# A latent-attention loop whose steps begin with transposes and value products instead of scores

## The chip, the cores and the metric

One core of one Trainium2 chip runs the whole kernel. Times are device microseconds (us). The engines named below are TensorE (PE; PEld are its weight loads), VectorE (DVE), ScalarE (ACT), GpSimd (POOL) and SyncE (SP), which starts transfers. Each engine takes its instructions strictly in the order in which they are written; between engines only semaphores hold one back for another. A change of about 0.3% is the least that these measurements can tell from none.

## The reference, cut to what matters

The kernel computes a small tower on 2 x 1024 tokens of width 128: an embedding by n-gram hashes, a retention layer, a mixture of experts, an attention layer and, last, a latent attention layer. Only this last layer is touched. Its core, for each of the 2 batches, 8 groups g of 16 heads h and 100 latents l:

```
qk  = einsum('bsghd,blgd->bghsl', q, kc) * DQK ** -0.5
att = softmax(qk, axis=-1)
z   = einsum('bghsl,blgd->bsghd', att, vc)          # then flattened to 16384 columns
zn  = l2norm(z) * wz_g1
h1  = silu(zn @ wz_w1 + wz_b1)
```

The queries are never made: for each head the query weights are first multiplied into the latents' keys (`wk`), and the norm's gain, the latents' values and `wz_w1` into one matrix (`share`). So a head costs scores `x @ wk`, a softmax, its transposition, `attT @ vc` for the sum of squares that the norm needs, and `attT @ share` for the output.

## The kernel before, in words

The latent loop stands in `latent` and runs from about 1310 us to 3005 us of the span. Heads are taken in fives (`q`, 26 of them in a batch, the last of three heads), tokens in blocks of 512 (`c`, two in a batch). A step `n` is one head `j` of one five on one block: 512 steps in all, ten for a five, five for each block. Every engine has its own loop over `n`, and the order of the calls in it is the order of its instructions.

What is done once a tile (128 tokens by five heads of 100 latents, 416 tiles):
- `score(k)` on PE (L2222): three matmuls of 500 columns into one of the two banks of `ps_s`. The scores of tile k wait until the bank of tile k-2 was read (`shifted`).
- `shift(k)` on DVE: maximum (L1905) and subtraction (L1910).
- `exponentials(k)` on ACT (L2092), then `total(k)` on DVE (L1917, L1919), one tile late, and `weight(k)` on POOL (L1860) and `copy_last(k)` on ACT (L2101), which make the weights `att`.

The four tiles of a block are scored 8, 7, 5 and 4 steps ahead of the block's first step. So in a block the steps with j = 0, 1, 2, 3 have one tile each and the step with j = 4 has none.

What is done once a step (head):
- `turn(n)` on PE (L2251): four transposes of `att` into `ps_t`, the only bank for them. It waits for `attT_ready` of head n-1, that is, until that bank was read.
- `high(n)` on ACT (L2111) and `low(n)` on DVE (L1925) copy `ps_t` as a rounded value and its remainder into `attT`. `low` waits for `high`, and raises `attT_ready`.
- `reduce_heads(n)` on PE (L2283): three matmuls, the value products, into `ps_z`, the only bank for them. It waits for `attT_ready` of head n and for `squared` of head n-1.
- `square(n)` on ACT (L2118) reads `ps_z` and raises `squared`; `add_squares` on POOL (L1873) sums.
- `add(n)` on PE (L2272): six matmuls of 512 columns, the output products, into `ps_h`. There is none for j = 4, since the fifth head is packed into spare rows of the other four.

What is done once a five: `make_wk` on PE (L2229) at the step with j = 4 of the second block, then `high_wk` on ACT and `low_wk` on DVE (L2125, L1938); `make_share` in three pieces (L2238, then L2132 on ACT and L1944 on DVE): two heads at j = 3 and two at j = 4 of the first block, one at j = 3 of the second; `scale_wq`, `mean_wq` and `centre_wq` on POOL and DVE.

ScalarE's loop is not edited. Its order in a step is what the two edited loops meet:

```
for n in range(-LEAD, END):
    if n in wk_at:
        high_wk(wk_at[n], spare_bank(n))
    if n in share_at:
        high_share(*share_at[n], spare_bank(n))
    if 0 <= n + 1 < K:
        high(n + 1)
    ...
    for k in scored(n)[-1:]:
        exponentials(k)
    if 0 <= n < K:
        square(n)
    for k in finished(n)[-1:]:
        copy_last(k)
```

## Time and profile before

| what | value |
|---|---|
| time, median of 3 runs | 3001.16 us (2992.91 to 3001.7) |
| span of the profiled execution | 3028.8 us |
| PE busy over the span | 2763.4 us, 91% |
| DVE busy | 2304.7 us, 76% |
| POOL busy | 2066.4 us, 68% |
| ACT busy | 1750.5 us, 58% |
| PE's share of the chain that ended last | 47% |

The profiled execution has no time of its own beside its span; that span is 27.6 us above the median of the timed runs. A profile's table counts an engine as busy while an instruction of it runs; with matmuls, whose ends are modelled, short gaps between them are counted in. A window view gives the same for a stretch, with the clock that TensorE was granted (1.00 is 2.4 GHz, 0.50 is 1.2 GHz). A timeline lists instructions by start, merged where the same kind follows itself; in brackets stands how long the engine was idle before it and who ended that.

### The profile page before, as it was taken

The page shows a single profiled execution, that of the slowest core. Times are in us where ns is not written, and L with a number is a line of the kernel's source. Part 1 is how long each engine was busy: PE and PEld are TensorE (multiplying, and loading weights), DVE is VectorE, ACT ScalarE, POOL GpSimd, SP SyncE. Part 2 cuts the span into 40 slices and gives each one's busy share as a digit, 9 for nine tenths or more (in the row PEclk, how much of TensorE's full clock was granted, in tenths as well). Part 3 has the DMA queues.
Part 4 walks back from the last instruction along what each step waited for, and adds up shares of the span by engine and source line. Part 5 has one row for each costly group of instructions (what it writes and reads, how often), then busy time and mean ns, then how long its engine had stood idle before and what let it go on. Part 6 is the DMA issues. An engine that isn't in the chain of part 4 may idle for free.

```text
span 3028.8 us, 44705 instructions
## 1 busy us (share of the span) xinstructions
PE 2763.4 (91%) x14694; PEld 2254.7 (74%) x14726; DVE 2304.7 (76%) x4021; ACT 1750.5 (58%) x3390; POOL 2066.4 (68%) x1503
## 2 busy tenths in 40 slices
PE   1698887888999999689999999999999999999998
PEld 1366665776888888568888888888777787788886
DVE  1599888436666666578888888888888888888885
ACT  0498877335666666346665655665555555566553
POOL 7199876105777777347777777777777777677773
PEclk7799999798999999899999999999999999999998
DMA  2011000000000000100111101111010101111100
GB/s 83 15 24 27 22 22 8 29 29 1 1 1 1 1 1 1 64 32 33 35 46 35 45 32 35 46 35 43 33 34 32 46 32 35 39 45 35 38 27 8
DMA packets 44691, 87.00 MB, mean 29 GB/s; under 512 B 10676, under 2 KB 24780, under 8 KB 43824
## 3 DMA queue, kind: packets, MB, share of 16 engines
q1 hardware_dynamic: 42928, 81.00, 8.3%
q0 software_dynamic: 1536, 3.15, 0.4%
q8 instruction: 121, 1.98, 0.3%
q14 instruction: 106, 0.87, 0.1%
HBM read 64.44 MB, written 1.05 MB: 22 GB/s over the span
## 4 chain that ended last, share of the span: by engine, by line
PE 47%; DVE 5%; issue 3%; POOL 1%; ACT 1%; POOLq 0%; ACTq 0%; DVEq 0%
PE lat_ps_h L2272 17%; PE lat_ps_z L2283 10%; PE lat_ps_s L2222 8%; PE lat_ps_t L2251 7%; PE lat_ps_s L2238 3%; PE lat_ps_s L2229 2%; POOL lat_zz L1873 1%; DVE latm_attT L1925 1%; DVE latm_sc L1910 1%; DVE latm_top L1905 1%; DVE latm_tot L1917 1%; DVE lat_wq_sum L1930 0%; DVE lat_share L1944 0%; ACT lat_zsq L2118 0%; ACT lat_share L2132 0%
## 5 line engine op out<-in xcount | busy, mean ns | idle before, releaser
L1860 POOL TENSOR_TENSOR latm_att<-latm_sc,latm_tot 128x500 f32<-128x500 f32 (+1 forms) x416 | 421.5, 1013 | 433.1 <-DVE latm_tot L1919 422.3
L2272 PE MATMUL lat_ps_h<-latm_attT,lat_share 125*128 125x512 f32 (+1 forms) x2472 | 682.8, 408 | 22.3 <-DVE latm_attT L1925 19.0
L1873 POOL TENSOR_TENSOR lat_zz<-lat_zz,lat_zsq 128x512 f32<-128x512 f32 x507 | 657.0, 1296 | 20.4 <-ACT lat_zsq L2118 13.0
L2111 ACT CAST latm_attT<-lat_ps_t 125x512 fp32r<-125x512 f32 (+1 forms) x512 | 301.8, 589 | 618.4 <-PE lat_ps_t L2251 618.4
L2272 PEld LDWEIGHTS lat_ps_h<-latm_attT,lat_share 125*128 125x128 f32 (+1 forms) x2472 | 460.2, 189 | 150.4 <-DVE latm_attT L1925 45.6
L2283 PE MATMUL lat_ps_z<-latm_attT,lat_vc 100*128 100x512 f32 x1536 | 483.9, 423 | 0.2 <-ACT lat_zsq L2118 0.2
L1067 POOL TENSOR_SCALAR mha_probs<-mha_probs,mha_inv 128x1024 f32<-128x1024 f32 x128 | 364.7, 2850 | 112.3 <-DVE mha_inv L1288 112.3
L1925 DVE TENSOR_TENSOR latm_attT<-lat_ps_t,latm_attT 125x512 fp32r<-125x512 f32 (+1 forms) x512 | 347.9, 680 | 102.9 <-ACT latm_attT L2111 102.5
L2222 PE MATMUL lat_ps_s<-lat_wk,lat_xr 128*128 128x500 f32 (+1 forms) x1248 | 350.3, 389 | 11.7 <-PEq L97 4.8
L371 POOL TENSOR_TENSOR ret_probs<-ret_probs,ret_shared 128x1024 f32<-128x1024 f32 x128 | 306.5, 2428 | 46.7 <-ACT ret_probs L587 46.7
L2251 PEld LDWEIGHTS lat_ps_t<-ident,latm_att 128*125 128x125 f32 (+1 forms) x2048 | 283.4, 174 | 64.1 <-POOL latm_att L1860 16.7
L2251 PE MATMUL lat_ps_t<-ident,latm_att 128*125 128x128 f32 (+1 forms) x2048 | 313.9, 275 | 1.8 <-DVE latm_attT L1925 1.7
L2118 ACT ACTIVATE lat_zsq<-lat_ps_z 128x512 f32<-128x512 f32 x512 | 302.6, 591 | 14.3 <-PE lat_ps_z L2283 4.7
L1910 DVE TENSOR_TENSOR latm_sc<-lat_ps_s,latm_top 128x500 f32<-128x500 f32 (+1 forms) x416 | 278.8, 670 | 14.3
L1905 DVE TENSOR_REDUCE latm_top<-lat_ps_s 128x5 f32<-128x500 f32 (+1 forms) x416 | 277.1, 666 | 15.6 <-PE lat_ps_s L2222 3.9
L2222 PEld LDWEIGHTS lat_ps_s<-lat_wk,lat_xr 128*128 128x128 f32 x1248 | 235.1, 190 | 68.2 <-issue 6.8
L2092 ACT ACTIVATE latm_sc<-latm_sc 128x500 f32<-128x500 f32 (+1 forms) x416 | 256.6, 618 | 48.5 <-DVE latm_sc L1910 48.5
L1917 DVE TENSOR_REDUCE latm_tot<-latm_sc 128x5 f32<-128x500 f32 (+1 forms) x416 | 272.8, 656 | 1.5 <-ACT latm_sc L2092 1.5
L2283 PEld LDWEIGHTS lat_ps_z<-latm_attT,lat_vc 100*128 100x128 f32 x1536 | 251.2, 190 | 22.6 <-ACT lat_zsq L2118 0.4
L1295 DVE TENSOR_TENSOR mha_probsT<-mha_psT,mha_probsT 128x512 fp32r<-128x512 f32 x256 | 164.6, 684 | 95.7 <-ACT mha_probsT L1222 95.7
L1222 ACT CAST mha_probsT<-mha_psT 128x512 fp32r<-128x512 f32 x256 | 138.0, 590 | 155.3 <-PE mha_psT L1135 154.2
L1119 PE MATMUL mha_psS<-mha_keys,mha_xr 128*128 128x512 f32 x768 | 209.1, 407 | 1.2 <-ACT mha_probs L1213 1.2
(375 smaller groups left out, 4783.4 us busy)
## 6 DMA issues: line engine op xcount, KB each, us to landing
lat_w_in<-in_w_fives SPq DMA_DIRECT2D x52, 640.0 KB, 4.2
lat_wq_in<-in_wq_fives SPq DMA_DIRECT2D x52, 320.0 KB, 2.9
lat_share<-lat_share SPq DMA_DIRECT2D x200, 50.0 KB
ret_qk_head<-ret_qk_parts SPq DMA_DIRECT2D x256, 32.0 KB, 2.0
moe_w<-in_W SPq DMA_DIRECT2D x2, 1024.0 KB, 5.4
ret_xpos<-in_xpos_q SPq DMA_DIRECT2D x1, 1024.0 KB
ret_xpos<-in_xpos_k SPq DMA_DIRECT2D x1, 1024.0 KB
latw_wkv<-in_Wkv SPq DMA_DIRECT2D x1, 1024.0 KB
```

What stands on the lines that cost most here:

```text
L371: nc.gpsimd.tensor_tensor(probs[:, k % 4].rearrange("p (j s) -> p j s", j=TB), probs[:, k % 4].rearrange("p (j s) -> p j s", j=TB), decay[ ...
L1067: nc.gpsimd.tensor_scalar(probs[:, step % 4], probs[:, step % 4], inv[:, step % TB:step % TB + 1], None, ALU.mult).then_inc(s["normed"], 1)
L1860: nc.gpsimd.tensor_tensor(att[:, k % SLOTS].rearrange("p (j l) -> p j l", j=QH)[:, 0:n, 0:L], sc[:, u, 0:n * L].rearrange("p (j l) -> p j ...
L1873: nc.gpsimd.tensor_tensor(dst, dst, zsq[:, n % 2], ALU.add).then_inc(s["zz_added"], 1)
L1905: e.tensor_reduce(top[:, k % 2, 0:n], src, AX.X, ALU.max).then_inc(s["topped"], 1)
L1910: e.tensor_tensor(sc[:, k % 3, 0:n * L].rearrange("p (j l) -> p j l", j=n), src, top[:, k % 2, 0:n].unsqueeze(2).to_broadcast([P, n, L]), ...
L1917: e.tensor_reduce(tot[:, u, 0:n], sc[:, u, 0:n * L].rearrange("p (j l) -> p j l", j=n), AX.X, ALU.add).then_inc(s["summed"], 1)
L1925: e.tensor_tensor(attT[0:w, n % 2, 1], ps_t[0:w, :], attT[0:w, n % 2, 0].bitcast(F32), ALU.subtract).then_inc(s["attT_ready"], 1)
L2222: mm = e.matmul(ps_s[:, k % 2, cols], xr[:, x_part, tile * P:(tile + 1) * P], wk[:, q % 2, w_part, cols], start=(i == 0), stop=(i == 2))
L2251: mm = e.transpose(ps_t[0:w, i * P:(i + 1) * P], att[:, (k + i) % SLOTS, j * ROWS:j * ROWS + w], ident[:])
L2272: mm = e.matmul(ps_h[:, f, c, :], share[0:w, q % 2, w_part, cols], attT[0:w, n % 2, a_part], start=(n % NS in (0, QH) and (a_part, w_part) ...
L2283: mm = e.matmul(ps_z[:], vc[:, v_part, group(q, j)], attT[0:L, n % 2, a_part], start=(i == 0), stop=(i == 2))
```

## The change

Two loops are written in another order; no instruction's operands change, and ScalarE, GpSimd and SyncE keep their order.

```diff
@@ VectorE's loop
                 for n in range(-LEAD, END):
+                    if 0 <= n + 1 < K:
+                        low(n + 1)
                     for k in scored(n)[:-1]:
                         shift(k)
                         total(k - 1)
...
                     for k in finished(n)[-1:]:
                         total(k)
-                    if 0 <= n + 1 < K:
-                        low(n + 1)
                     if n - 2 in wq_at:
                         mean_wq(wq_at[n - 2])
@@ TensorE's loop
                 for n in range(-LEAD, END):
+                    if 0 <= n + 1 < K:
+                        turn(n + 1)
+                    if 0 <= n < K:
+                        reduce_heads(n)
                     for made in (n - 2, n - 1):
...
                     if 0 <= n < K:
                         add(n)
-                    if 0 <= n + 1 < K:
-                        turn(n + 1)
-                    if 0 <= n < K:
-                        reduce_heads(n)
                     if n > scored_at[KT - 1]:
```

TensorE, around the end of a five's second block, before: a step is the scores (L2222), a share piece if there is one (L2238), the output products (L2272), the transposes (L2251) and the value products (L2283). L2229 is `make_wk`.

```order
L2222 MATMUL lat_ps_s<-lat_wk,lat_xr 128x500 x3
L2238 MATMUL lat_ps_s<-lat_w_in,lat_vcg 100x256
L2272 MATMUL lat_ps_h<-latm_attT,lat_share 128x512 x6
L2251 MATMUL lat_ps_t<-ident,latm_att 100x128 x4
L2283 MATMUL lat_ps_z<-latm_attT,lat_vc 128x512 x3
L2229 MATMUL lat_ps_s<-lat_kcT,lat_wq 128x100 x5
L2251 MATMUL lat_ps_t<-ident,latm_att 125x128 x4
L2283 MATMUL lat_ps_z<-latm_attT,lat_vc 128x512 x3
L2222 MATMUL lat_ps_s<-lat_wk,lat_xr 128x500 x3
```

And now, at the same place of the program:

```order
L2251 MATMUL lat_ps_t<-ident,latm_att 100x128 x4
L2283 MATMUL lat_ps_z<-latm_attT,lat_vc 128x512 x3
L2222 MATMUL lat_ps_s<-lat_wk,lat_xr 128x500 x3
L2238 MATMUL lat_ps_s<-lat_w_in,lat_vcg 100x256
L2272 MATMUL lat_ps_h<-latm_attT,lat_share 128x512 x6
L2251 MATMUL lat_ps_t<-ident,latm_att 125x128 x4
L2283 MATMUL lat_ps_z<-latm_attT,lat_vc 128x512 x3
L2229 MATMUL lat_ps_s<-lat_kcT,lat_wq 128x100 x5
L2251 MATMUL lat_ps_t<-ident,latm_att 125x128 x4
L2283 MATMUL lat_ps_z<-latm_attT,lat_vc 128x512 x3
L2222 MATMUL lat_ps_s<-lat_wk,lat_xr 128x500 x3
```

The cyclic order of the kinds in a step with output products is the same; what moved is the step from which transposes and value products come. The fourth head's scores, share piece and output products now stand behind the fifth head's transposes and the fourth's value products, and `make_wk` behind the transposes of the next block's first head, not ahead of them.

ScalarE in the same stretch, alike in both kernels: the copy of the share piece (L2132, 256 columns) and of `wk` (L2125) stand ahead of the step's `high` (L2111), and the exponential (L2092) ahead of the square of the value products (L2118).

```order
L2132 CAST lat_share<-lat_ps_s 100x256
L2111 CAST latm_attT<-lat_ps_t 100x512
L2092 ACTIVATE latm_sc<-latm_sc 128x500
L2118 ACTIVATE lat_zsq<-lat_ps_z 128x512
L2101 ACTIVATE latm_att<-latm_sc,latm_tot 128x4x25
L2125 CAST lat_wk<-lat_ps_s 128x500
L2111 CAST latm_attT<-lat_ps_t 125x512
```

Nothing moved here; the transposes that its `high` copies are issued one place earlier on TensorE than before.

VectorE at the end of a first block, before: maximum and subtraction (L1905, L1910), the remainder of a share piece (L1944), the totals (L1917, L1919), then `low` (L1925).

```order
L1905 TENSOR_REDUCE latm_top<-lat_ps_s 128x5
L1910 TENSOR_TENSOR latm_sc<-lat_ps_s,latm_top 128x500
L1944 TENSOR_TENSOR lat_share<-lat_ps_s,lat_share 100x512
L1917 TENSOR_REDUCE latm_tot<-latm_sc 128x5
L1919 RECIPROCAL latm_tot<-latm_tot 128x5
L1925 TENSOR_TENSOR latm_attT<-lat_ps_t,latm_attT 100x512
L1944 TENSOR_TENSOR lat_share<-lat_ps_s,lat_share 100x512
L1925 TENSOR_TENSOR latm_attT<-lat_ps_t,latm_attT 125x512
```

And now:

```order
L1925 TENSOR_TENSOR latm_attT<-lat_ps_t,latm_attT 100x512
L1905 TENSOR_REDUCE latm_top<-lat_ps_s 128x5
L1910 TENSOR_TENSOR latm_sc<-lat_ps_s,latm_top 128x500
L1944 TENSOR_TENSOR lat_share<-lat_ps_s,lat_share 100x512
L1917 TENSOR_REDUCE latm_tot<-latm_sc 128x5
L1919 RECIPROCAL latm_tot<-latm_tot 128x5
L1925 TENSOR_TENSOR latm_attT<-lat_ps_t,latm_attT 125x512
L1944 TENSOR_TENSOR lat_share<-lat_ps_s,lat_share 100x512
```

The remainder of the fifth head (100 rows) now stands ahead of the step's maximum and subtraction, and that of the next block's first head ahead of the second share piece.

## Rows read from the trace of the kernel before

**Rows 1.** Windows of 200 us, first and second batch; columns as its heading says.
```profile
core 0: us, PE busy (x) PEld busy (x) DVE busy (x) ACT busy (x) POOL busy (x), PEclk, DMA share, GB/s
1400.00:1600.00 200.00, 200.00 (x1021) 164.16 (x1020) 169.34 (x302) 120.55 (x253) 154.29 (x136) 1.00 0.11 38
2200.00:2400.00 200.00, 191.03 (x978) 155.02 (x977) 172.86 (x316) 113.66 (x236) 143.22 (x125) 1.00 0.10 36
```

**Rows 2.** Waits from 1250 to 2950 us: who waited, total, times, longest.
```profile
PEld lat_ps_h L2272 <- DVE latm_attT L1925: 44.9, 61, 1.9
PE lat_ps_h L2272 <- DVE latm_attT L1925: 19.0, 23, 1.5
```

**Rows 3.** Timeline, step without share piece: start, duration, instruction, idle time before it.
```profile
1334.62 0.94 PE L2283 MATMUL lat_ps_z<-latm_attT,lat_vc 100*128 100x512 f32 x3
1334.91 0.59 ACT L2111 CAST latm_attT<-lat_ps_t 125x512 fp32r<-125x512 f32 x1 [1.35 <-PE lat_ps_t L2251]
...
1335.39 0.63 ACT L2092 ACTIVATE latm_sc<-latm_sc 128x500 f32<-128x500 f32 x1
1335.41 0.84 PE L2222 MATMUL lat_ps_s<-lat_wk,lat_xr 128*128 128x500 f32 x3
1335.52 0.69 DVE L1925 TENSOR_TENSOR latm_attT<-lat_ps_t,latm_attT 125x512 fp32r<-125x512 f32 x1 [0.26 <-ACT latm_attT L2111]
...
1335.91 0.59 ACT L2118 ACTIVATE lat_zsq<-lat_ps_z 128x512 f32<-128x512 f32 x1
...
1336.29 0.68 DVE L1905 TENSOR_REDUCE latm_top<-lat_ps_s 128x5 f32<-128x500 f32 x1
...
1336.39 0.38 ACT L2101 ACTIVATE latm_att<-latm_sc,latm_tot 128x100 f32<-128x100 f32 x1
...
1337.01 0.68 DVE L1910 TENSOR_TENSOR latm_sc<-lat_ps_s,latm_top 128x500 f32<-128x500 f32 x1
...
1337.49 0.60 PE L2251 MATMUL lat_ps_t<-ident,latm_att 128*125 128x128 f32 x4
1337.60 0.66 DVE L1917 TENSOR_REDUCE latm_tot<-latm_sc 128x5 f32<-128x500 f32 x1
```

**Rows 4.** Timeline, steps j = 3 and j = 4 of a first block, with share pieces.
```profile
1338.62 0.84 PE L2222 MATMUL lat_ps_s<-lat_wk,lat_xr 128*128 128x500 f32 x3
...
1339.31 1.02 PE L2238 MATMUL lat_ps_s<-lat_w_in,lat_vcg 128*100 128x256 f32 x4
...
1340.37 0.59 ACT L2132 CAST lat_share<-lat_ps_s 100x512 fp32r<-100x512 f32 x1 [0.38 <-PE lat_ps_s L2238]
...
1341.58 0.60 PE L2251 MATMUL lat_ps_t<-ident,latm_att 128*100 128x128 f32 x4
...
1342.71 1.03 PE L2238 MATMUL lat_ps_s<-lat_w_in,lat_vcg 128*100 128x256 f32 x4
...
1344.88 0.85 PE L2222 MATMUL lat_ps_s<-lat_wk,lat_xr 128*128 128x500 f32 x3
```

**Rows 5.** Timeline of PE, steps j = 3 and j = 4 of a second block.
```profile
2208.52 0.85 PE L2222 MATMUL lat_ps_s<-lat_wk,lat_xr 128*128 128x500 f32 x3
2209.20 0.59 PE L2238 MATMUL lat_ps_s<-lat_w_in,lat_vcg 128*100 128x256 f32 x2
...
2212.17 1.26 PE L2229 MATMUL lat_ps_s<-lat_kcT,lat_wq 128*128 128x100 f32 x10
...
2214.43 0.84 PE L2222 MATMUL lat_ps_s<-lat_wk,lat_xr 128*128 128x500 f32 x3
```

**Rows 6.** Timeline near the loop's end: PE held until ACT's copy is done.
```profile
2966.22 0.59 ACT L2111 CAST latm_attT<-lat_ps_t 100x512 fp32r<-100x512 f32 x1 [1.25 <-PE lat_ps_t L2251]
...
2966.86 1.22 PEld L2272 LDWEIGHTS lat_ps_h<-latm_attT,lat_share 100*128 100x128 f32 x6 [0.41 <-ACT latm_attT L2111]
2966.86 1.66 PE L2272 MATMUL lat_ps_h<-latm_attT,lat_share 100*128 100x512 f32 x6
```

**Rows 7.** Line L2229, once a five: shortest/median/longest ns, first and last start.
```profile
L2229 PE MATMUL lat_ps_s<-lat_kcT,lat_wq x502: 247/275/535, 1325.5 to 2931.7; 128*128 128x100 f32 x168
```

**Rows 8.** Windows in which PE had gaps, in three lengths.
```profile
369.00:382.00 13.00, 9.30 (x54) 6.58 (x54) 12.86 (x16) 10.15 (x17) 11.24 (x5) 1.00 0.00 0
1318.70:1322.00 3.30, 0.69 (x3) 0.48 (x3) 2.96 (x7) 0.70 (x2) 1.19 (x2) 1.00 0.00 0
1322.00:1325.40 3.40, 0.39 (x2) 0.00 (x0) 3.30 (x8) 1.38 (x3) 3.22 (x3) 0.50 0.00 0
```

## The prediction, made before the changed kernel was run

> **What bounds the kernel now.** I read the windows first, then the waits, then a few steps of the timeline. In the first batch of the latent loop TensorE is busy all the 200 us of a window, in the second 191 of 200, at full clock; VectorE has 169 to 173 of 200 [rows 1]. The waits name little that TensorE loses: 19.0 us for `low` ahead of output products, seen as 44.9 us on its weight loads [rows 2]. So the loop is bound by TensorE's own work, and the most that another order can give back is some 45 us. The timeline shows how that is held together: score to score takes 3.21 us (1335.41 to 1338.62) [rows 3, 4], and in that step every other engine's answer is ready long before TensorE asks for it. ScalarE's exponential at 1335.39 works on the tile scored in the step before, and the square 0.52 us later finds its value products ready: neither has an idle time before it [rows 3]. The question is whether this lead survives.
>
> **The change, part by part.** No instruction is added or removed; the sum is one of waits. TensorE's round is still scores, output products, transposes, value products. But the value products are now `reduce_heads(n)` in front of the scores of the same step n, whereas ScalarE still does the exponential of step n before the square of step n, and the value products of step n+1 wait for that square. Before, the value products of a step came after its scores and its output products, so that the square had the whole of the next step's scores and output products as cover. Now this ring closes once a step: scores(k), maximum and subtraction, exponential(k), square(n), value products(n+1), scores(k+1).
>
> Its length, all with S the start of the scores:
> - Scores 0.84, and 0.05 for the semaphore: from the end of ScalarE's copy to TensorE's start is 2966.81 to 2966.86 [rows 6]. I take 0.05 for every such hand-over. Maximum starts at S+0.90.
> - Maximum to subtraction 0.72 (1336.29 to 1337.01), subtraction 0.68 [rows 3]: exponential at S+2.35 with its hand-over.
> - Exponential to square 0.52 (1335.39 to 1335.91), square 0.59 [rows 3]: done at S+3.46.
> - Value products at S+3.51; to the scores 0.79 (1334.62 to 1335.41) [rows 3] plus 0.10, since a group that starts from rest is that much longer (my estimate: 1.66 us for six matmuls, from rest) [rows 6]. Next scores at S+4.40.
>
> So a step with scores takes 4.40 in place of 3.21. TensorE's output products and the next transposes lie within it (transposes begin at S+2.08, 1337.49 less 1335.41) [rows 3]. ScalarE's `high` follows the square and the copy of the fifth head, 0.48 each by square to copy [rows 3]: about S+3.83; `low` 0.61 later, and VectorE is free for the next maximum 0.77 after that (1334.91, 1335.52, 1336.29) [rows 3], at S+5.21, just ahead of the S+5.30 at which the ring asks for it. `low` is thus not what decides here, nor is VectorE: `total` fits in between.
>
> Steps with a share piece or `wk` have a second wait. ScalarE copies that piece before it does `high`; the piece comes on TensorE after the scores, and VectorE, whose `low` is now first, waits for `high` and does not touch the scores until then. For j = 3 with four matmuls: piece copied from S+1.75 (1338.62 to 1340.37) [rows 4], `high` at 2.23, `low` at 2.84, maximum at 3.61, exponential 5.06, square done 6.17, value products of j = 4 at 6.22. There the second piece starts 0.89 later, 7.11; copy 1.06 after it (1339.31 to 1340.37) [rows 4], 8.17; `high` 8.65, `low` 9.26 to 9.95. The transposes of the next step wait for that `low`, the bank being single: 10.00, and the scores follow after 1.13 (1341.58 to 1342.71, rows 4, transposes and value products) plus 0.10: 11.23. Before it was 6.26 (1338.62 to 1344.88) [rows 4].
> For the second block the piece at j = 3 is half as large: its matmuls end at S+1.27 (0.68 and 0.59) [rows 5], so copy 1.32, `high` 1.80, `low` 2.41, maximum 3.18, exponential 4.63, square done 5.74, value products 5.79, `wk` 6.68 with 1.26 [rows 5], its copy 7.99, `high` 8.47, `low` to 9.77, transposes 9.82, scores 11.05. Before: 5.91 (2208.52 to 2214.43) [rows 5].
>
> Ten steps hold six intervals of the plain kind and one of each of these: 6 x 4.40 + 11.23 + 11.05 = 48.7 us. From the first `wk` to the last (step -1 to step 492, 1325.5 to 2931.7) [rows 7] the loop took 1606 us for 493 steps; now 49.3 x 48.7 = 2401, so +795 us. This has the 45 us of present waits in it, since it is set against the measured 1606. The some 13 scored steps behind the last `wk` give 13 x 1.19 = +15. The rest, the last dozen steps and all other layers, is as it was.
>
> For a cost from both sides: the hand-overs could be 0.02, which takes 0.1 us off the three of a plain step's ring and some 1.0 off ten steps, -50 us for the loop; `high` behind a copy of half size may start sooner than 0.48, -0.3 in ten steps and -15 in all; and the 0.10 for starting from rest, about ten times in ten steps, may be nothing, another -50. Upward there is the clock. Before, TensorE is never at rest; now it would rest 0.8 us in a plain step (from the end of the transposes, S+2.68, to 3.51), and in a j = 3 step 3.60 to 6.22 with only transposes in it, again some 2 us in j = 4. Where TensorE worked 9.30 of 13 us it kept 1.00, much as in the plain steps; but after 3.3 us with 0.69 of work it stood at 0.50 [rows 8]. At 0.50 a matmul of L2229 took 535 ns in place of 275 [rows 7], so the scores and value products of one ring cost 0.84 + 0.79 more. I price a fall at 2.5 us (one ring and part of another) and count six of them in the loop, +15, with 0 and one at each of the 98 pairs of copies as the ends.
> The Trainium skill, page "TensorE: Matmul & The Clock Gate", section "HAM oscillation — how this bites in real kernels", says that bursts parted by waits can lose the clock in every round of a loop. The windows show both a case where it does and one where it does not [rows 8]; by that rule the sum would be the last rival's below, by the first of them the +15 would be nothing.
> The same page, section "Step-by-step: what each phase is for", lets weight loads be pulled ahead of running matmuls. If that held across a wait, the 0.10 for starting from rest would go; the trace speaks against it, as the weight load itself sat idle 0.41 us and began with its matmul [rows 6].
>
> Sum against the profiled span of 3028.8: 795 + 15 + 15 = +825, 3854. The median of the timed runs is 3001.16, and the same +825 gives 3826.
>
> **Rivals.**
> - *Only the share steps pay (slower, but far less).* If the square did not stand behind the exponential, plain steps would stay at 3.21, and j = 3 to the next scores would be set by `low` alone: transposes at 3.58, scores 9.03 and 8.8 in place of 6.26 and 5.91, +5.7 in ten steps, +280: 3281 us. Against it: ScalarE's order in the text of its loop, and 0.52 us between the two [rows 3].
> - *The lows come sooner and their waits go (faster).* `low` leads VectorE's step, and output products now follow their `low` by a whole step; the 44.9 us [rows 2] vanish and no ring closes: 2956 us. It decides if the value products find their square done, that is, if maximum, subtraction, exponential and square (2.6 us by the terms above) fit between the scores and the next value products, for which output products and transposes leave 1.40 + 0.36 us. They do not.
> - *Nothing changes,* because the round is the same cyclic one: 3001 us. It would need the lead of one step on ScalarE, which the text gives up.
> - *The clock falls at every pair of copies.* 98 falls x 2.5 us = +245 in place of 15: 4056 us. For it the window with only 0.69 us of work [rows 8]; against it the transposes inside the gap of a j = 3 step.
>
> **How the numbers follow.** Forecast 0.83, clock 0.10, only share steps 0.04, faster 0.02, no change 0.01. The forecast's own range is 3720 (all three low ends) to 3920 (about 40 falls). For 8 in 10 I widen the upper end part of the way to the clock's case: 3720 to 3970. Faster by over 0.3% 0.02, within 0.3% (what a measurement of this kernel can tell from no change) 0.01, slower 0.97.
>
> **What would show it.** In the waits of the changed kernel: TensorE's value products L2283 held by ScalarE's square L2118, about 0.8 us in some 300 steps; its transposes L2251 held by `low` L1925 about 2 us in about 100 steps; no wait of output products for `low`. On ScalarE the exponential L2092 would be idle before nearly each, released by the subtraction L1910. TensorE's busy share in the loop would fall to about two thirds, with `wk` every 48 to 49 us. If `wk` comes every 38 us the ring is not closed; if the granted clock of the loop is below 0.95, the clock term was too small.

## The result, and the profile after

The changed kernel takes 3924.65 us (median of 4 runs, 3915.45 to 3951.17) beside 2997.03 us for the kernel before: a ratio of 1.3116, 95% interval 1.3076 to 1.3156. The forecast was 3826 us with a range of 3720 to 3970.

The busy times are nearly what they were; the span is longer. First the head of the page after:

```profile
span 3913.6 us, 44706 instructions
...
PE 3099.2 (79%) x14694; PEld 2437.7 (62%) x14726; DVE 2302.6 (59%) x4021; ACT 1768.2 (45%) x3390; POOL 2064.5 (53%) x1503
...
PEclk8999978999998888888888888889999889988888
```

VectorE, ScalarE and GpSimd are busy as long as before. TensorE has 3099 us in place of 2763, with the same matmuls: part of them ran at the lower clock, as the row of clock digits says: 8 and 9 over the loop, where one digit covers about 98 us.

Windows of the two batches, which answer to [rows 1], and below them line L2229, which answers to [rows 7]:

```profile
1400.00:1600.00 200.00, 153.57 (x648) 118.30 (x648) 106.17 (x189) 76.39 (x158) 97.33 (x86) 0.89 0.06 21
2200.00:2400.00 200.00, 153.84 (x641) 118.16 (x640) 106.87 (x191) 77.42 (x159) 96.54 (x86) 0.88 0.07 24
```

```profile
L2229 PE MATMUL lat_ps_s<-lat_kcT,lat_wq x502: 247/275/426, 1295.5 to 3800.6; 128*128 128x100 f32 x168
```

In 200 us TensorE does 648 matmuls where it did 1021. From the first `wk` to the last are now 2505 us, against 1606: +899 us of the 928. Behind the last `wk` come 113.0 us (3913.6 less 3800.6), before 97.1: +16. The first `wk` starts at 1295.5 us, before at 1325.5: about the 27.6 us by which the profiled span of before lies above its median, and they stand ahead of the loop.

The waits of the loop, 1310 to 3800 us, which answer to [rows 2]:

```profile
DVE latm_attT L1925 <- ACT latm_attT L2111: 996.5, 447, 5.4
ACT latm_sc L2092 <- DVE latm_sc L1910: 953.0, 395, 3.9
...
PE lat_ps_z L2283 <- ACT lat_zsq L2118: 357.5, 348, 1.8
PE lat_ps_t L2251 <- DVE latm_attT L1925: 230.1, 197, 1.9
```

The old wait of the output products (L2272) for `low` is gone. Two new ones hold TensorE for 588 us: value products for the square, transposes for `low`. And ScalarE's exponential now waits for the subtraction 395 times; from 1310 to 2932 us of the kernel before it did so 65 times.

One plain step, which answers to [rows 3]:

```profile
1613.66 0.96 PE L2283 MATMUL lat_ps_z<-latm_attT,lat_vc 100*128 100x512 f32 x3 [0.30 <-ACT lat_zsq L2118]
...
1614.46 0.85 PE L2222 MATMUL lat_ps_s<-lat_wk,lat_xr 128*128 128x500 f32 x3
...
1615.34 0.68 DVE L1905 TENSOR_REDUCE latm_top<-lat_ps_s 128x5 f32<-128x500 f32 x1 [0.27 <-PE lat_ps_s L2222]
1616.06 0.68 DVE L1910 TENSOR_TENSOR latm_sc<-lat_ps_s,latm_top 128x500 f32<-128x500 f32 x1
...
1616.77 0.62 ACT L2092 ACTIVATE latm_sc<-latm_sc 128x500 f32<-128x500 f32 x1 [2.42 <-DVE latm_sc L1910]
1617.29 0.58 ACT L2118 ACTIVATE lat_zsq<-lat_ps_z 128x512 f32<-128x512 f32 x1
...
1617.93 0.96 PE L2283 MATMUL lat_ps_z<-latm_attT,lat_vc 100*128 100x512 f32 x3 [0.78 <-ACT lat_zsq L2118]
...
1618.73 0.85 PE L2222 MATMUL lat_ps_s<-lat_wk,lat_xr 128*128 128x500 f32 x3
```

From the first scores on, each row starts when the one above it has ended or is about to: the ring of the forecast, link by link. Scores to scores is 4.27 us. The value products whose square is taken at 1617.29 were done at 1614.62 (first row), 2.7 us earlier; the square stood behind an exponential that had nothing to work on.

Two long intervals while the clock held, and the one at 1623.01 where it did not, which answer to [rows 4, 5]:

```profile
2651.59 0.85 PE L2222 MATMUL lat_ps_s<-lat_wk,lat_xr 128*128 128x500 f32 x3
...
2662.16 0.85 PE L2222 MATMUL lat_ps_s<-lat_wk,lat_xr 128*128 128x500 f32 x3
...
2675.70 0.85 PE L2222 MATMUL lat_ps_s<-lat_wk,lat_xr 128*128 128x500 f32 x3
...
2686.70 0.84 PE L2222 MATMUL lat_ps_s<-lat_wk,lat_xr 128*128 128x500 f32 x3
```

```profile
1623.01 0.84 PE L2222 MATMUL lat_ps_s<-lat_wk,lat_xr 128*128 128x500 f32 x3
...
1629.04 1.65 PE L2283 MATMUL lat_ps_z<-latm_attT,lat_vc 100*128 100x512 f32 x3 [1.67 <-ACT lat_zsq L2118]
1630.48 1.91 PE L2238 MATMUL lat_ps_s<-lat_w_in,lat_vcg 128*100 128x256 f32 x4
...
1635.52 1.16 PE L2222 MATMUL lat_ps_s<-lat_wk,lat_xr 128*128 128x500 f32 x3
```

The two intervals of a five, scores to scores, that hold a pair of copies, called long below, are 10.57 us over a `wk` (forecast 11.05) and 11.00 over a pair of share pieces (11.23). The one at 1623.01, with 3.4 us at the lower clock in it, takes 12.51: value products take 1.65 in place of 0.94, the share piece 1.91 in place of 1.03.

### The profile page after: what moved, and what is told of

Read it like the earlier page. It is cut to its first block, busy times and chain, and to the rows that moved or that the text cites. A ratio compares the mean times of both kernels' runs of the same rounds, so it can differ in the third digit from the quotient of the medians.

```text
span 3913.6 us, 44706 instructions
## 1 busy us (share of the span) xinstructions
PE 3099.2 (79%) x14694; PEld 2437.7 (62%) x14726; DVE 2302.6 (59%) x4021; ACT 1768.2 (45%) x3390; POOL 2064.5 (53%) x1503
## 4 chain that ended last, share of the span: by engine, by line
issue 42%; POOL 21%; PE 2%; DVE 1%; ACT 1%; POOLq 0%; ACTq 0%; DVEq 0%
POOL lat_zz L1873 15%; POOL latm_att L1860 2%; POOL lat_wq L1842 1%; POOL lat_vcg L1850 1%; PE lat_ps_z L2283 1%; PE lat_ps_s L2222 1%; DVE latm_sc L1910 0%; DVE latm_top L1905 0%; PE lat_ps_h L2272 0%; ACT lat_zsq L2118 0%; PE lat_ps_t L2251 0%; ACT latm_attT L2111 0%; POOLq L1872 0%; DVE latm_attT L1925 0%; PE lat_ps_s L2229 0%
## 5 line engine op out<-in xcount | busy, mean ns | idle before, releaser
L1925 DVE TENSOR_TENSOR latm_attT<-lat_ps_t,latm_attT 125x512 fp32r<-125x512 f32 (+1 forms) x512 | 354.2, 692 | 1035.3 <-ACT latm_attT L2111 1034.1
L2283 PE MATMUL lat_ps_z<-latm_attT,lat_vc 100*128 100x512 f32 x1536 | 548.5, 470 | 369.4 <-ACT lat_zsq L2118 368.8
L2272 PE MATMUL lat_ps_h<-latm_attT,lat_share 125*128 125x512 f32 (+1 forms) x2472 | 725.7, 433 | 0.0
L2092 ACT ACTIVATE latm_sc<-latm_sc 128x500 f32<-128x500 f32 (+1 forms) x416 | 255.2, 614 | 999.3 <-DVE latm_sc L1910 999.3
L2272 PEld LDWEIGHTS lat_ps_h<-latm_attT,lat_share 125*128 125x128 f32 (+1 forms) x2472 | 517.1, 210 | 124.1 <-issue 1.0
L2283 PEld LDWEIGHTS lat_ps_z<-latm_attT,lat_vc 100*128 100x128 f32 x1536 | 278.2, 209 | 473.0 <-ACT lat_zsq L2118 445.2
L2251 PE MATMUL lat_ps_t<-ident,latm_att 128*125 128x128 f32 (+1 forms) x2048 | 353.4, 298 | 240.7 <-DVE latm_attT L1925 237.7
L2251 PEld LDWEIGHTS lat_ps_t<-ident,latm_att 128*125 128x125 f32 (+1 forms) x2048 | 300.7, 190 | 365.6 <-DVE latm_attT L1925 231.8
L2222 PE MATMUL lat_ps_s<-lat_wk,lat_xr 128*128 128x500 f32 (+1 forms) x1248 | 391.4, 427 | 9.1 <-PEq L97 4.8
L2111 ACT CAST latm_attT<-lat_ps_t 125x512 fp32r<-125x512 f32 (+1 forms) x512 | 299.5, 585 | 140.5 <-PE lat_ps_t L2251 139.9
L1905 DVE TENSOR_REDUCE latm_top<-lat_ps_s 128x5 f32<-128x500 f32 (+1 forms) x416 | 277.9, 668 | 124.3 <-PE lat_ps_s L2222 120.7
L2222 PEld LDWEIGHTS lat_ps_s<-lat_wk,lat_xr 128*128 128x128 f32 x1248 | 261.1, 210 | 73.0 <-issue 6.8
L2118 ACT ACTIVATE lat_zsq<-lat_ps_z 128x512 f32<-128x512 f32 x512 | 300.0, 586 | 8.0 <-POOL lat_zz L1873 4.0
L1910 DVE TENSOR_TENSOR latm_sc<-lat_ps_s,latm_top 128x500 f32<-128x500 f32 (+1 forms) x416 | 278.9, 670 | 14.3
L1917 DVE TENSOR_REDUCE latm_tot<-latm_sc 128x5 f32<-128x500 f32 (+1 forms) x416 | 272.7, 656 | 0.0
L2132 ACT CAST lat_share<-lat_ps_s 100x512 fp32r<-100x512 f32 (+1 forms) x151 | 77.7, 515 | 308.5 <-PE lat_ps_s L2238 308.5
```

The lines of the kernel that those rows point to most:

```text
L1910: e.tensor_tensor(sc[:, k % 3, 0:n * L].rearrange("p (j l) -> p j l", j=n), src, top[:, k % 2, 0:n].unsqueeze(2).to_broadcast([P, n, L]), ...
L1925: e.tensor_tensor(attT[0:w, n % 2, 1], ps_t[0:w, :], attT[0:w, n % 2, 0].bitcast(F32), ALU.subtract).then_inc(s["attT_ready"], 1)
L2111: e.copy(attT[0:w, n % 2, 0], ps_t[0:w, :]).then_inc(s["attT_high"], 1)
L2118: e.activation(zsq[:, n % 2], ps_z[:], ACT.Square).then_inc(s["squared"], 1)
L2222: mm = e.matmul(ps_s[:, k % 2, cols], xr[:, x_part, tile * P:(tile + 1) * P], wk[:, q % 2, w_part, cols], start=(i == 0), stop=(i == 2))
L2251: mm = e.transpose(ps_t[0:w, i * P:(i + 1) * P], att[:, (k + i) % SLOTS, j * ROWS:j * ROWS + w], ident[:])
```

## The experiments

Every kernel was timed beside the kernel before on the same chip. Waits below are of 1360 to 2700 us. A fall is an unbroken stretch at a granted clock of 0.50 in the trace's clock records; falls are counted from a kernel's first `wk` to its last, and a table at the end of this section has them for every run. In the diffs of ScalarE's loop "high", "square", "exp" and "copy_last" stand for the calls with their conditions.

### Each half of the change alone

The first keeps TensorE's order of before, the second VectorE's.

```diff
 VectorE, for n in range(-LEAD, END):
+    low(n + 1)                       # first kernel: only this, moved from behind total(k)
 TensorE, for n in range(-LEAD, END):
+    turn(n + 1); reduce_heads(n)     # second kernel: only this, moved from behind add(n)
```

> Only VectorE's half of the change: `low` leads its step, TensorE as before. Theory (rings on ScalarE and VectorE): TensorE still issues the transposes at a step's end, so `low`, now first, makes the whole step of VectorE wait for them, and the maximum, the exponential, the square and the copy of the fifth head follow; from `high` round to the next `high` that is 0.61 + 0.77 + 0.72 + 0.73 + 0.52 + 0.48 + 0.27 = 4.1 us in place of 3.22 in a step with scores, so about 38 us in ten steps and some 3290 us, slower by 9 to 10%. Rival (the loss of the whole change comes from TensorE's order alone, and `low` first only spares TensorE its waits for it): 2960 to 3000 us.

Measured: 3746.05 us, ratio 1.2499 [1.2474, 1.2523]. Far above both expectations. Its waits:

```profile
PE lat_ps_s L2238 <- DVE lat_share L1944: 69.4, 27, 2.6
PE lat_ps_s L2229 <- DVE lat_share L1944: 65.4, 28, 2.3
PE lat_ps_z L2283 <- ACT lat_zsq L2118: 56.8, 107, 1.3
```

The ring was there at 3.91 us a plain step (1612.10 to 1616.01), near what I had worked out for it. What I missed: with `low` first, VectorE comes to the scores and to `low_share` so late that TensorE waits for the banks of `ps_s` at every pair of pieces. The clock fell 96 times too, 375 us at 0.50, which the sum did not have either.

> Only TensorE's half of the change: transposes and value products first, VectorE as before, with `low` behind the totals. Theory: the ring is now transposes, value products, scores, maximum, subtraction, totals, `low`, next transposes: 1.13 + 0.90 + 0.72 + 0.60 + 0.70 + 0.10 + 0.74 = 4.9 us in a plain step, and about 10 us from the scores of j = 3 to the next scores, so some 49 us in ten steps and about 3850 us, near the whole change. TensorE's waits are then for `low` (L1925), not for the square. Rival (the square behind the exponential is all that costs, in both): the same 4.27 us a plain step as in the whole change, 3900 us, with the waits on the square.

Measured: 3914.35 us, 1.3052 [1.3024, 1.3079]. One wait holds TensorE:

```profile
PE lat_ps_t L2251 <- DVE latm_attT L1925: 386.2, 265, 2.5
```

So the theory's ring through VectorE, and not the rival's wait for the square: a plain step takes 4.94 us (2607.02 to 2611.96) for the 4.9 expected, a long interval 9.81 or 10.06 (from 2592.27 and from 2616.83). Either half alone closes a ring, each a different one, and the two do not add: 25% and 31% singly, 31% together. That this half and the whole change cost the same is chance: at full clock a five takes 49.4 us here and 47.2 there, but there are 70 falls (251 us) here and 95 (566 us) there.

### ScalarE follows, one move at a time

To the changed kernel's ScalarE loop, the square ahead of the exponential; `high` ahead of the copies of share and `wk`; both.

```diff
 for n in range(-LEAD, END):
+    high(n + 1)           # second and third kernel
+    square(n)             # third kernel here; first kernel: directly ahead of exp
     high_wk / high_share
-    high(n + 1)
     exp(k)
-    square(n)
     copy_last(k)
```

> The whole change, and on ScalarE the square of a step ahead of its exponential. Theory: the ring over the square opens. What is left in a plain step is the ring high, low, maximum, subtraction, totals, copy of the fifth head, high: 0.61 + 0.77 + 0.72 + 0.60 + 0.70 + 0.12 + 0.27 = 3.8 us; in the share steps `low` behind `high` behind the piece's copy stays, about 9 us from the scores of j = 3 to the next. Ten steps 40.6 us, about 3410 us. Rival (the loss is all in the share steps and in the clock, the square only fills a wait that another would take): 3850 us or more, with TensorE's waits moved to `low`.

Measured: 3560.15 us, 1.186 [1.1827, 1.1894]. Plain steps take 3.2 to 3.8 us, the longest 3.84 (1498.50 to 1502.34), for the 3.8 expected. TensorE now waits for `low` (145.3 us in 129 times), and the square has found another to wait for:

```profile
ACT lat_zsq L2118 <- POOL lat_zz L1873: 272.3, 213, 2.6
```

On GpSimd `add_squares` stands behind `weight`, which waits for the totals. I had not put that in the sum. But the 150 us above the sum are nearly all the clock's. Two fives at full clock, and two later ones:

```profile
1466.07:1547.77 81.70, 68.52 (x324) 52.50 (x325) 52.98 (x97) 41.32 (x81) 48.92 (x43) 1.00 0.09 30
1592.02:1680.70 88.68, 76.42 (x325) 59.02 (x325) 53.23 (x97) 41.86 (x81) 48.84 (x43) 0.88 0.08 29
```

At full clock a five takes 40.85 us for the 40.6 expected, with a lower clock 44.3; there are 84 falls, 391 us. 49.3 fives of 40.85 would be 2014 us, and the loop took 2163.

> The whole change, and on ScalarE `high` ahead of the copies of share pieces and `wk`; square still behind the exponential. Theory: plain steps stay at 4.27 us, the two long intervals fall from 12 or so to about 7.4 us, since `low` and with it the maximum no longer wait for the piece; ten steps 40.4 us, about 3410 us; with the long gaps gone the granted clock of the loop is 1.00. Rival (the clock falls from the gap of 0.8 us in each plain step, not from the long ones): the clock stays near 0.88 and the time is 100 to 150 us longer than that.

Measured: 3446.63 us, 1.1495 [1.147, 1.1521], with `wk` every 40.9 us in the first batch, and the granted clock at 0.99 over the 1340 us where the changed kernel has 0.87. The second row is a long interval, over a pair of share pieces:

```profile
1360.00:2700.00 1340.00, 1120.59 (x5311) 879.57 (x5312) 908.22 (x1606) 624.08 (x1300) 794.23 (x694) 0.99 0.09 30
```

```profile
1557.63 0.84 PE L2222 MATMUL lat_ps_s<-lat_wk,lat_xr 128*128 128x500 f32 x3
...
1565.35 0.85 PE L2222 MATMUL lat_ps_s<-lat_wk,lat_xr 128*128 128x500 f32 x3
```

The square ahead of the exponential shortens the plain steps. This move leaves them at 4.27 us, as its expectation said, and takes the second wait out of the long intervals: 7.72 us here for 11.00, and 7.48 over a `wk` for 10.57. It gives back 478 us of 928. Not all of that is the ring: falls go from 95 to 9, and at 1.7 to 1.8 us a fall (next section) some 150 us of the 478 are the clock's, by estimate. The rival, that the gap of 0.8 us in a plain step brings the clock down, is out: the gap is still there.

> The changed kernel with both moves of ScalarE at once: high first, then the square, then the copies of share and wk, the exponential, and copy_last at the end of the step. Theory: the two delays are of different kinds of step, so the savings add, less what one hides of the other. Plain steps about 3.8 us as with the square alone (there GpSimd's add_squares behind weight is next), share steps about 8.5; 360 us and 478 us saved singly, together about 3130 to 3200 us. Rival: the savings overlap because one ring holds both, and the time is above 3350.

Measured: 3390.77 us, 1.129 [1.1273, 1.1308]: the rival was right in the number. Of 365 and 478 us singly, 534 remain together. The clock has a part in that as well: 59 falls, where `high` first alone has 9. The square waits for GpSimd 298 times here:

```profile
ACT lat_zsq L2118 <- POOL lat_zz L1873: 439.6, 298, 2.6
...
ACT latm_att L2101 <- DVE latm_tot L1919: 99.7, 259, 2.5
```

### What the falls of the clock cost

The changed kernel with transposes of the identity where TensorE rests in the long steps; no result uses them.

```diff
+    # at the step behind a j = 4 without scores: wait for VectorE's part of the j = 3 piece, 12 transposes into the spare bank
     turn(n + 1)
+    # at a step j = 4 without scores: wait for the last shift, 8 transposes into the spare bank
     reduce_heads(n)
```

> The changed kernel with idle TensorE work and nothing else: in a step with j = 4 eight transposes of the identity into the free bank of ps_s ahead of the value products, and twelve more at the start of the step behind it, ahead of its transposes. They fill most of the two waits of 2 to 3 us that a pair of copies makes; no result uses them. Theory: of the 924 us that the change cost, about 741 are the waits by themselves (4.3 us a plain step, 11 us a long interval at full clock) and about 160 are what some 98 falls of TensorE's clock cost, 1.6 us each; with the gaps filled there are fewer than 20 falls and the time is 3760 to 3800 us, with a wk every 47.5 us. Rival: the slow clock only fills time in which TensorE would wait anyway, and the long intervals are 12.5 us for a wait I have not seen; then the granted clock rises and the time stays at 3880 to 3925.

Measured: 3767.89 us, 1.2549 [1.253, 1.2568]: 157 us less, with more instructions and the same rings. A plain step is 4.27 us here too. The pair of share pieces (L2243 here) from its scores to the next:

```profile
1645.97 0.84 PE L2227 MATMUL lat_ps_s<-lat_wk,lat_xr 128*128 128x500 f32 x3
...
1652.80 1.03 PE L2243 MATMUL lat_ps_s<-lat_w_in,lat_vcg 128*100 128x256 f32 x4
...
1656.95 0.84 PE L2227 MATMUL lat_ps_s<-lat_wk,lat_xr 128*128 128x500 f32 x3
```

10.98 us, the 11.00 of the changed kernel where its clock held. The changed loop has 95 falls, 566 us in all, and this one 8, 40 us. 87 falls fewer for 157 us is 1.8 us a fall; by the loops alone, 2505.1 and 2356.9 us, it is 1.7. So the slow clock did not only fill time in which TensorE would have waited; it lengthened the ring, which runs through value products and scores.

### ScalarE's last call and GpSimd

From the kernel with `high` and square first (3391 us): `copy_last` of a tile in the next step, behind `high`; that and `add_squares` ahead of `weight` on GpSimd; and the latter without the former.

```diff
 ScalarE
     high(n + 1)
+    copy_last(k)  for the tile of step n - 1     # first and second kernel
     square(n)
     high_wk / high_share
     exp(k)
-    copy_last(k)
 GpSimd                                            # second and third kernel
+    add_squares(n - 1)
     weight(k)
-    add_squares(n - 1)
```

> As the kernel with high and square both first, but copy_last of a tile is done in the next step, behind that step's high. Theory: copy_last ends the ring scores, subtraction, exponential, total, copy_last, high; taking it out of that place leaves plain steps waiting only for GpSimd (square waits for add_squares of two steps before, and that stands behind weight, which waits for total), about 3.4 us, 3090 to 3160 us in all. Rival: copy_last was not in the way, and the time is that of the kernel without this move within 0.3%.

Measured: 3365.51 us, 1.1204 [1.1187, 1.1221]. A gain of 25 us only; the square still waits for GpSimd, 488.2 us in 303 times, more than before the move. Neither the theory (3090 to 3160 us) nor the rival (no change within 0.3%) came true.

> As the kernel with copy_last late, and GpSimd's add_squares ahead of weight. Theory: the last ring of a plain step is opened, so plain steps are bound by TensorE's work again, 3.2 us, and the share steps keep at most 1 to 2 us of wait per pair; 2985 to 3050 us, that is, the change's order of VectorE and TensorE costs nothing by itself if ScalarE and GpSimd follow it. Rival: low still waits for maximum and subtraction, or the pair of copies still costs 2 us or more, and the time is above 3100. That it comes out over 0.3% faster than the kernel before I give 2 in 10.

Measured: 2982.17 us, 0.9941 [0.9928, 0.9955]: faster than the kernel before. TensorE's waits, and below them a window:

```profile
PE lat_ps_t L2251 <- DVE latm_attT L1925: 12.6, 28, 1.0
PE lat_ps_z L2283 <- ACT lat_zsq L2118: 1.0, 2, 0.5
```

```profile
1400.00:1600.00 200.00, 200.00 (x1032) 166.68 (x1031) 170.51 (x307) 122.87 (x254) 154.64 (x135) 1.00 0.11 38
```

1032 matmuls in the window of [rows 1] that had 1021. From the first `wk` to the last are 1593.8 us, before 1606.2. The rings are open, with the change in place.

> The 2982 us kernel (high and square first on ScalarE, copy_last in the next step, add_squares ahead of weight on GpSimd) with copy_last put back to the end of its step. Without GpSimd's move that place of copy_last cost only 25 us (3391 against 3366 us). Theory: a ring through it is there as well, high, low, maximum, subtraction, total, copy_last, next high: 3.71 us by the starts in that kernel (13.38 to 17.09 without the share copy in between), so plain steps take 3.2 to 3.8 us and it lies at 3180 to 3300 us; two rings of nearly one length hid each other. Rival: copy_last is worth the same 0 to 30 us here, 2980 to 3010 us, and GpSimd's move alone was the second half of the cure.

Measured: 3174.64 us, 1.0591 [1.057, 1.0611]; the theory, 5 us below its range. So where `copy_last` stands is worth 192 us once GpSimd has moved and 25 us before, and GpSimd's move is worth 383 with it and 216 without. Two waits of nearly one length hid each other. But it is not a ring of the plain step, as the theory had it. In this kernel `copy_last` waits on ScalarE:

```profile
ACT latm_att L2101 <- DVE latm_tot L1919: 94.1, 293, 2.5
```

and yet a plain step takes 3.22 us, as in the 2982 us kernel. The loss is in the long intervals. Over a pair of share pieces at full clock, first this kernel, then the 2982 us one:

```profile
1522.69 0.84 PE L2222 MATMUL lat_ps_s<-lat_wk,lat_xr 128*128 128x500 f32 x3
...
1530.74 0.84 PE L2222 MATMUL lat_ps_s<-lat_wk,lat_xr 128*128 128x500 f32 x3
```

```profile
1492.70 0.84 PE L2222 MATMUL lat_ps_s<-lat_wk,lat_xr 128*128 128x500 f32 x3
...
1498.88 0.84 PE L2222 MATMUL lat_ps_s<-lat_wk,lat_xr 128*128 128x500 f32 x3
```

8.05 against 6.18 us, and a five of 35.3 against 31.4. With GpSimd unmoved the same interval is 8.23 (`copy_last` late) or 8.72 (at the end). Falls are in the differences too: 59 and 69 in the kernels with GpSimd unmoved, 3 and 1 with it moved.

### The same moves without the change, or with half of it

ScalarE and GpSimd as in the 2982 us kernel; TensorE and VectorE as before, then with VectorE's half, then with TensorE's. The table behind the expectations holds all four.

```diff
 TensorE
+    turn(n + 1); reduce_heads(n)     # third kernel only
 VectorE
+    low(n + 1)                       # second kernel only
 ScalarE and GpSimd, in all three
+    high(n + 1); copy_last(k) for the tile of step n - 1; square(n)
+    add_squares(n - 1) ahead of weight(k)
```

> The kernel before, with its own orders of TensorE and VectorE, and with the three moves of ScalarE and the one of GpSimd. It tells whether the 2982 us of the same moves on top of the change owe anything to the change. Theory: the change's order of VectorE and TensorE is worth nothing by itself; here transposes and value products stand at the end of a step, square and high of the next step's start find them done, TensorE is busy all the time in both, and this kernel takes 2975 to 2990 us too. Rival: low behind maximum, subtraction and totals is what loses the 45 us of waits and the second batch's 34 to 36 us cycles; then this one stays at 2995 to 3005 us, and the 0.6% belongs to the change.

> VectorE's half of the change with the same moves of ScalarE and GpSimd, TensorE as before. Theory: transposes stand at the end of a step, so VectorE, low first, reaches the step's scores only 4 us after they began; plain steps still hide that (3.2 us), but at j = 3 the share piece is freed 6 us after the scores' start where TensorE asks for it at 4 us, and two pairs a ten lose 2 to 3 us each: 3150 to 3350 us. Rival: with high and square early the waits for low_share are gone as well, 2985 to 3010 us.

> TensorE's half of the change with the same moves of ScalarE and GpSimd, VectorE as before. Theory: the ring of this half does not go through ScalarE's order: transposes, value products, scores, maximum, subtraction, total, low, next transposes; 4.8 to 5.0 us a step, so it stays near the 3914 us of this half alone (3750 to 3920 us), TensorE's transposes waiting for low and its value products for nothing. Rival: it falls to about 3000 us as with both halves, since the exponential ahead of the square was the only cause.

| TensorE | VectorE | time, us | ratio, 95% interval |
|---|---|---|---|
| as before | as before | 3420.76 | 1.1404 [1.1385, 1.1423] |
| as before | `low` first | 3654.75 | 1.2184 [1.2158, 1.2210] |
| transposes first | as before | 3914.01 | 1.3043 [1.3017, 1.3069] |
| transposes first | `low` first | 2982.17 | 0.9941 [0.9928, 0.9955] |

Waits of the first of these:

```profile
ACT latm_attT L2111 <- PE lat_ps_t L2251: 683.7, 327, 5.5
...
PE lat_ps_s L2238 <- DVE lat_share L1944: 62.3, 32, 1.9
PE lat_ps_h L2272 <- DVE latm_attT L1925: 51.0, 89, 1.2
PE lat_ps_s L2229 <- DVE lat_share L1944: 46.9, 32, 1.5
```

Both my theory (2975 to 2990) and its rival (2995 to 3005) fell. `high`, first on ScalarE, waits for transposes that TensorE issues last, and the copies of share and `wk` behind it come late, so that TensorE waits for their banks. The wait of `high` by itself would prove little: the kernel before has it too, 493.2 us in 329 times. I had followed only the plain steps, of which most stay near 3.2 us (1619.45 to 1622.66); the one ahead of the `wk` interval takes 3.92 (1643.30 to 1647.22), and the long intervals 7.9 to 9.9. There are 69 falls as well, 259 us, which neither forecast had. For VectorE's half the theory named the right wait, the share pieces (L2238 for `low_share` 75.1 us and for the subtraction 92.4), and was 300 us short, with 119 falls (456 us) not in its sum. For TensorE's half it was right in place and near in size:

```profile
PE lat_ps_t L2251 <- DVE latm_attT L1925: 388.4, 264, 2.5
```

Its time is that of this half with ScalarE untouched (3914.35), so ScalarE's and GpSimd's order have no part in that ring.

### The falls of the clock, run by run

From the first `wk` to the last, by the clock records of each trace:

| kernel | time, us | falls | us at 0.50 |
|---|---|---|---|
| before | 3001 | 1 | 3 |
| changed | 3925 | 95 | 566 |
| VectorE's half | 3746 | 96 | 375 |
| TensorE's half | 3914 | 70 | 251 |
| square first | 3560 | 84 | 391 |
| `high` first | 3447 | 9 | 30 |
| both first | 3391 | 59 | 210 |
| filler | 3768 | 8 | 40 |
| `copy_last` late | 3366 | 69 | 237 |
| and GpSimd | 2982 | 1 | 5 |
| GpSimd, `copy_last` at the end | 3175 | 3 | 12 |
| before, with ScalarE's and GpSimd's moves | 3421 | 69 | 259 |
| the same and VectorE's half | 3655 | 119 | 456 |
| the same and TensorE's half | 3914 | 63 | 227 |

So a difference of two times in this document is one of rings and of falls together, unless both kernels have few falls.

## Why the prediction was right, and where not

- **What bounds the kernel before:** right. With all waits gone the loop is 12 us shorter, and the best version 0.6% faster; the forecast had put the most that an order can give at 45 us.
- **The ring of the plain step:** right, 4.27 us for 4.40, with every link in the rows. The 0.13 is mostly the 0.10 I added for a group that starts from rest: value products to scores took 0.80 (1617.93 to 1618.73), as without a rest. So the row of [rows 6], from a stretch at the loop's end, did not carry over, and the low end of that term was true.
- **The long steps:** right, 11.00 for 11.23 and 10.57 for 11.05 where the clock held.
- **The sum without the clock:** where no fall lies in it, a five takes 47.2 to 48.4 us, most often 47.2 (forecast 48.7). At 47.4 the 49.3 fives make 2337 us, +731 for the forecast's +795; the loop of the filler kernel, with 8 falls, took 2357. The steps behind the last `wk` gave +16 for +15.
- **The clock:** the term that was mis-sized. I had counted six falls at 2.5 us, +15, and gave "the clock falls at every pair of copies" as a rival at 98 falls, +245. There were 95. The price is 1.7 to 1.8 us a fall (2505 less 2337 over 95; 148 or 157 over 87 in the kernel with filler), about +168 for the loop. The rival was thus right in the number of falls and wrong in their price, and its 4056 us is further off than the forecast. Its price, too high, leant on the 535 ns of [rows 7], which is the first matmul of that group at the lower clock; those behind it took 421. The step that failed is the reading of [rows 8]: that a window with work 9.30 of 13 us keeps the clock does not say what two waits close together do. A pair's gap looks like this after:

```profile
1618.80:1627.30 8.50, 7.15 (x34) 5.27 (x32) 4.08 (x8) 2.45 (x5) 4.33 (x4) 1.00 0.00 1
1627.30:1629.00 1.70, 0.07 (x1) 0.00 (x0) 1.70 (x3) 1.11 (x2) 0.00 (x0) 1.00 0.00 0
1629.00:1632.40 3.40, 3.35 (x7) 1.98 (x7) 0.21 (x2) 0.38 (x1) 3.08 (x3) 0.51 0.15 49
```

TensorE worked 7.15 of 8.50 us, then had 0.07 of 1.70, and stood at 0.50 for the 3.4 us behind it, in which it was busy all the time. The rule that the forecast quoted from the Trainium skill, page "TensorE: Matmul & The Clock Gate", section "HAM oscillation — how this bites in real kernels", names what happened, though not in every round: 66 of the 97 long intervals have time at 0.50 in them.
- **How the errors add:** 64 us too much in the rings (795 less 731) and 153 too little in the clock (168 less 15), with 1 behind the last `wk`, leave 90 too little; the measured change is +928 against +825, 103 more. Of the other 13 us, 9 are that the profiled execution, 3915.45 us, was the fastest of the four runs, whose median is 3924.65 and whose granted clock goes from 0.903 in the fastest to 0.884 in the slowest; 4 are the median of the kernel before, 2997.03 us here and 3001.16 in the forecast. That the time lies within the range owes something to luck: the two errors are of opposite sign, and 3925 is above the 3920 that the forecast called its own range, inside only by what was added for the clock. The three low ends are 50, 15 and 50 us and give 3711, or 3696 with no fall at all, not 3720.
- **Rivals:** "only the share steps pay" fell by the 4.27; "the lows come sooner" was right that the waits of L2272 would go, but rings took their place. The full set of moves, at 2982 us, comes within 26 us of its 2956.
- **What was expected in the trace after:** value products held by the square some 0.8 us in 300 steps: 357.5 us in 348, 1.0 each. Transposes held by `low` about 2 us in 100: 230.1 us in 197, so the sum was right and the waits are twice as many and half as long. No wait of output products: none. TensorE's busy share did not fall to two thirds; it is 153.57 of 200 us, part of it at the lower clock. And the sign given for a clock term too small, a granted clock below 0.95 in the loop, came: it is 0.89.

What the forecast did not see at all are two further holds, through GpSimd's `add_squares` and through `copy_last`. They came to light only when the first two rings were opened.

Left open: why the clock holds in some stretches of the changed kernel with the same waits. From 2630 to 2830 us it stood at 0.98 with 677 matmuls in 200 us. The interval at 2675.70 lies there, and the rests in it are those of the one at 1623.01, 1.67 us ahead of the value products and 1.89 ahead of the transposes. So the length of the rests alone does not decide; no run changed only that.

## What to carry to other kernels

In a loop spread over several in-order engines, each engine's list has a phase, and moving one call round the end of the loop in one list changes which step it belongs to relative to all others. Ask of each moved producer which instruction stands ahead of its consumer on the other engine and what that one waits for; if the answer leads back to the moved producer, there is a ring, and its length is the new step. Move all the lists by the same call, or none: with one, two or three of the four moved the kernel cost 12 to 31% more in the mixtures tried here (ScalarE alone and GpSimd alone were not), 5.9% more where only `copy_last` was left behind, and with all four 0.6% less than with none. And a saving measured alone says little while another wait of nearly the same length stands: `copy_last` was worth 25 us or 192. Last, count the falls of the clock before you put a difference down to a wait: with the square first alone, the 150 us over the sum were nearly all falls.

## What the runs showed of the hardware

- TensorE's granted clock fell to 0.50 95 times in the changed loop with rests of at most 1.9 us each: 1.67 and 1.89 us around the fall shown above. Filling both took nearly all falls away, 8 are left; which of the two is needed was not tried. The kernel with `high` first rests up to 2.0 us as well and has 9 falls; from 1310 to 2380 us, with 234 rests of 0.7 us on average, its clock stood at 1.00 throughout.
- Time at half clock costs far less than half of it: 566 us at 0.50 cost about 168, and 526 fewer gave back 148 to 157. That fits a ring of which only the TensorE links are slowed; no run measured it by itself.
- Idle work bought time: 3896 more instructions, transposes that nothing reads and their weight loads, made the kernel 157 us faster.
- A group of matmuls that starts after a rest of 0.8 us took 0.96 in place of 0.94, and the next group began 0.80 behind it: no start-up cost to speak of.
